# A decoder layer on eight cores: the first value matrix loaded in four column pieces in place of two

## What was changed

One entry of the table `LOADS` is changed, the number of pieces in which value 0 is loaded. Each piece is 128 rows of 2 KB where it was 128 rows of 4 KB, and it has a semaphore of its own, so value 0 takes four DMA issues where it took two. The matmul of chunk c waits for `parts[c * len(parts) // DC]`.

```diff
-LOADS = {("own_kv", 0): 1, ("own_q", 0): 4, ("value", 0): 2, ("key", 0): 2}
+LOADS = {("own_kv", 0): 1, ("own_q", 0): 4, ("value", 0): 4, ("key", 0): 2}
```

## The computation

```python
x = x + attn(layernorm(x), w_qkv, w_o)              # 32 heads of 16, causal, rotary
# cross-attention
n   = rmsnorm(layernorm(x), ln_weight)
h_q = (n   @ w_q.T).reshape(b, lq, 32, 128)         # w_q, w_k, w_v: 4096 x 512
h_k = (ctx @ w_k.T).reshape(b, lk, 32, 128)
h_v = (ctx @ w_v.T).reshape(b, lk, 32, 128)
p   = softmax(mask(h_q @ h_k.T + position_bias))
x   = x + (p @ h_v).reshape(b, lq, 4096) @ w_out.T
# last layer
x = x + layernorm(x) @ sum(alphas * bases).T
```

## Baseline

| what | before |
| --- | --- |
| time, median of 3 runs | 162.32 us (162.07 to 163.27) |
| span of the profiled execution, slowest core (core 5) | 161.2 us |
| spans of the eight cores | 158.6 to 161.2 us |
| PE busy | 154.7 us (96%) |
| DVE busy | 119.9 us (74%) |
| ACT busy | 82.3 us (51%) |
| DMA packets, bytes | 10957, 40.60 MB |

### One profiled run, no edit

The page is one execution under the profiler, slowest core; times in us unless marked ns, Lnnn a source line. Parts: engine busy times, 40 slices in busy tenths (PEclk is TensorE's granted clock), DMA queues, the critical chain, the costliest instruction groups (busy, mean ns, idle before and its releaser), DMA issues.

```text
span 161.2 us, 2926 instructions; the slowest of 8 cores (158.6 to 161.2 us)
## 1 busy us (share of the span) xinstructions
PE 154.7 (96%) x1131; PEld 135.8 (84%) x1131; DVE 119.9 (74%) x196; ACT 82.3 (51%) x209; POOL 4.5 (3%) x14
## 2 busy tenths in 40 slices
PE   7999799999999999999999999999999999999993
PEld 7853487988677798999898998898999999997892
DVE  1345144888897997976879979977979796788972
ACT  3104208868995902439283079291057564769210
POOL 2300000000000012000000000000000000000010
PEclk9999999999999999999999999999999999999999
DMA  5999999999999999999999999999978910000001
GB/s 158 108 372 263 327 333 331 327 305 348 320 312 323 355 331 311 274 316 343 352 328 349 318 281 366 342 344 307 340 258 258 348 59 0 0 0 0 0 4 65
DMA packets 10957, 40.60 MB, mean 252 GB/s; under 512 B 1344, under 2 KB 4672, under 8 KB 6976
## 3 DMA queue, kind: packets, MB, share of 16 engines
q1 hardware_dynamic: 10944, 40.42, 77.2%
HBM read 40.15 MB, written 0.26 MB: 251 GB/s over the span
## 4 chain that ended last, share of the span: by engine, by line
PE 79%; DMA 10%; SPq 4%; DVE 4%; issue 1%; DVEq 0%
PE psum L800 32%; DMA raw<-in_key 10%; PE psum L778 9%; PE psum L779 8%; PE psum L780 8%; PE psum L763 5%; PE psum L949 5%; PE psum L987 4%; SPq L269 2%; PE psum L842 1%; SPq L265 1%; PE psum L860 1%; DVE probsT L519 1%; SPq L288 1%; DVE probs L511 1%
## 5 line engine op out<-in xcount | busy, mean ns | idle before, releaser
L490 DVE TENSOR_TENSOR split_lo<-raw,split_hi 128x1024 fp32r<-128x1024 f32 x32 | 37.9, 1216 | 1.8 <-ACT split_hi L340 1.7
L340 ACT ACTIVATE split_hi<-raw 128x1024 fp32r<-128x1024 f32 x32 | 32.3, 1047 | 0.0
L800 PE MATMUL psum<-ctx,raw 128*128 128x128 f32 x256 | 31.0, 276 | 1.2 <-DMA raw<-in_key 1.2
L800 PEld LDWEIGHTS psum<-ctx,raw 128*128 128x128 f32 x256 | 29.7, 192 | 2.0 <-DMA raw<-in_key 1.0
L800 PE MATMUL psum<-xT,raw 128*128 128x128 f32 x256 | 29.9, 275 | 0.0
L800 PEld LDWEIGHTS psum<-xT,raw 128*128 128x128 f32 x256 | 29.4, 192 | 0.2
L372 ACT ACTIVATE xprobs<-xprobs,xnmax 128x128 f32<-128x128 f32 x32 | 12.5, 391 | 30.0 <-DVE xnmax L539 30.0
L349 ACT ACTIVATE probs<-probs,nmax 128x128 f32<-128x128 f32 x32 | 12.4, 389 | 7.6 <-DVE nmax L513 7.5
L511 DVE TENSOR_TENSOR probs<-psum,causal 128x512 f32<-128x512 f32 x8 | 5.5, 687 | 9.7 <-PE psum L842 9.7
L778 PE MATMUL psum<-split_hi,head_hi 128*128 128x512 f32 x28 | 12.3, 438 | 0.0
L778 PE MATMUL psum<-split_hi,cT_hi 128*128 128x512 f32 x28 | 12.1, 431 | 0.0
(11 more groups left out here) (132 smaller groups left out, 231.2 us busy)
## 6 DMA issues: line engine op xcount, KB each, us to landing
raw<-in_query SPq DMA_DIRECT2D x8, 1024.0 KB, 11.0
raw<-in_out SPq DMA_DIRECT2D x8, 1024.0 KB, 10.0
raw<-in_key SPq DMA_DIRECT2D x7, 1024.0 KB, 13.1
raw<-in_value SPq DMA_DIRECT2D x7, 1024.0 KB, 12.9
pos<-in_pos SPq DMA_DIRECT2D x8, 256.0 KB, 11.2
raw<-in_own_q SPq DMA_DIRECT2D x4, 256.0 KB, 8.0
raw<-in_value SPq DMA_DIRECT2D x2, 512.0 KB, 9.4
raw<-in_key SPq DMA_DIRECT2D x2, 512.0 KB, 13.1
```

The source lines that it names most:

```text
L340: nc.scalar.activation(half_of(split_hi, PLACE[m] % SPLIT, half), half_of(raw, slot(m), half), ACT.Copy).then_inc(s_hi, 1)
L490: nc.vector.tensor_tensor(half_of(split_lo, PLACE[m] % SPLIT, half), half_of(raw, slot(m), half), half_of(split_hi, PLACE[m] % SPLIT, half ...
L800: ins = nc.tensor.matmul(dst[:, h * P:(h + 1) * P], weights, rows[:, c, :], start=c == 0, stop=c == DC - 1)
```

## On the chip

Change in run time: +0.65%.

The changed kernel is slower: 163.89 us (median of 17 runs) against 162.73 us for the kernel before (17 runs taken alongside), a ratio of 1.0065 with a 95% interval of 1.004 to 1.009. The medians are of all runs; the ratio leaves out the few in which part of the chip ran at a lower granted clock, which is why it is not quite the quotient of the medians.

What follows compares the result with a forecast made beforehand. TensorE, busy for nearly the whole span, was taken as the bound. On the slowest core 0.49 us gained at value 0 was lost again waiting for key 0, sum nothing: 162.2 us, range 161.2 to 163.4 us.

Steps and rivals of the forecast that it cites:

- That the waits for key 0 and key 1 are what ends last here: Slowest core, first 25 us: after value 0, TensorE waits 0.78 us for key 0 and 0.38 us for key 1.
- Neither transfer is made smaller or moved ahead: Slowest core: key 0 and key 1 transfers stay unchanged, so 0.49 us gained at value 0 is lost waiting for key 0.
- A first piece of half the size gives back perhaps 0.4 us: Core 3, start of value 0: perhaps half of the 0.85 us wait returns, as far as key 0 is there early.
- The two more issues are mostly hidden: DMA queue: two more issues delay the keys' issue by up to 1.26 us, mostly hidden as the queue is ahead.
- The other side: Slowest core: later issue and smaller rows not hidden, both keys land 1.26 us later, 163.6 us; slower by over 1%: 0.13.

## Afterwards

### Why the prediction was wrong

The forecast was 162.2 us and no change; the time was 163.89 us, 0.65% slower than before and above the range of 161.2 to 163.4 us. It did stay within 1%, as was held likeliest. About 0.4 us of the miss is not the change's: the forecast was built on 162.32 us for the kernel before, which measured 162.73 us beside the changed one. The ratio of 1.0065 on 162.32 us gives 163.4 us.

**The main cause.** In four column pieces, each transfer reads 2 KB out of every 8 KB row of value 0 in HBM, and the first of these transfers read slowly. Their packets of 2 KB took 181, 112, 88 and 88 ns in the first to the fourth piece, and 85 to 86 ns in all four when each piece was contiguous in HBM. The mean rate of a core from 11 to 13 us fell from 319 to 218 GB/s with the DMA engines fully busy. Value 0 was whole at 16.8 us for 15.9 us, and key 1, behind it in the same queue, landed at 23.9 us for 22.7 us. TensorE began key 2 at 29.39 us for 28.58 us, and from there both kernels take 131.3 us to the end (means of the eight cores). With the same four pieces, issues and packets, but each piece contiguous in HBM in a tensor of its own, the rate was 403 GB/s and the time 162.59 us against 163.11 us for the kernel before on that chip, a ratio of 0.998.

**That the waits for key 0 and key 1 are what ends last here: right.** On the slowest core before, these waits are 0.78 and 0.38 us. Seven of eight cores of the changed kernel have such a wait, where two had one. Nor had TensorE any slack later: it reached key 2 0.81 us later, and the mean span grew by 0.82 us.

**"Neither transfer is made smaller or moved ahead", so a gain at value 0 is lost again in a longer wait for key 0 and the sum is nothing: this step failed.** It took the time of the keys' landing as given. The keys stand behind value 0 in one queue, and when value 0 is read at a lower rate they land later: key 0 was whole 1.1 us later and key 1 landed 1.2 us later. The term of the sum for the transfer itself was put at nothing. It measured 0.9 us at value 0 and 0.8 us at the start of key 2.

**"A first piece of half the size gives back perhaps 0.4 us": wrong on average.** It came on core 3, where value 0 started 0.93 us earlier. Over the eight cores, the first 256 KB landed at 14.46 us, and the first 512 KB had landed at 14.43 us. With contiguous pieces it does come: 13.52 us.

**"The two more issues are mostly hidden": right.** Over the eight cores the issue of key 1 started 1.2 us later and ended at the same time, 11.7 us. The contiguous pieces, with all four issues, lose no time. With value 0 in one piece, one issue fewer than before, key 1 moves by 0.05 us only.

**The other side** was named as both keys landing 1.26 us later and 163.6 us. The keys did land 1.1 and 1.2 us later, and part of the reason given, the smaller rows, was on the right track. But the 1.26 us were the time of two more issues, which are hidden, and the smaller rows had no price of their own. That the size fits is luck. At 163.6 us this side lies within 1%, so the chance of 0.13 for over 1% did not cover it, and the upper bound of the range was set below it.

**What is shown of the short runs, and what is not.** Packets of 2 KB are not slow as such: from 11 to 13 us the cores moved 400 to 403 GB/s with them when the piece was contiguous or its runs lay 4 or 10 KB apart, each in a tensor of its own. With the distance of 8 KB in such a tensor it was 276 GB/s and 3.65 us to the whole of value 0, for 2.6 to 2.9 us. So the distance slows value 0, but it does so only in the first pieces: at the same distance the packets of the third and fourth took 86 to 94 ns. Why the first pass over the rows is slow and a later one is not, no run shows. That it makes the whole loss of time is not shown. With the 8 KB distance in its own tensor the ratio was 1.005 (1.002 to 1.008), between that of the contiguous pieces, 0.998 (0.994 to 1.002), and that of the changed kernel, 1.0065, and touching both intervals. The mean span over the executions was 160.20 us (before on that chip: 159.85), for 160.05 us contiguous (before: 159.93) and 160.68 us changed. In a pair on one chip, one profiled execution each, key 1 landed at 23.77 us with the own tensor and at 24.97 us with the changed kernel, though both have the 8 KB distance. So part of the loss goes with the place of value 0 in the large tensor of all values, or with something that no run separates. How the memory maps its addresses no run shows either.

Nor is the landing of value 0 the whole account. When it is read fast, a slow stretch comes during key 0 instead (255 GB/s from 15 to 17 us with contiguous pieces, 372 in the changed kernel), and key 1 then lands at 23.4 us with the time still as before. With the chunks interleaved in two issues of 2 KB runs, value 0 was only 0.2 us late, the loss came at key 0, and the ratio was 1.0078. In all the runs with 2 KB packets, key 1 landed at 23.2 to 25.0 us, and with longer ones from 128 partitions at 22.7 to 22.8 us. Why the slow stretch behind value 0 exists stays open.

### What to carry to other kernels

A load cut into column pieces reads the same bytes in another order. Before splitting it, ask what runs each piece reads in memory and at what distance, and lay each piece out contiguously, which here took the first piece from 1.8 to 0.6 us behind the transfer ahead of it. A piece that is to land early is worth nothing if the queue behind it slows down: the wait that ended last here was for two matrices that the change did not touch.

Find the point behind which all variants take the same time, and compare the moment at which each reaches it. Here that is the start of key 2, 131.2 to 131.3 us before the end in all seven kernels profiled at a clock of 0.99 or more, and it says more than the landing of the piece that was changed.

When a finer split gives no gain in a DMA-bound stretch, try the coarser one: value 0 in one piece did as well as in two (0.9973, interval 0.9943 to 1.0002), although TensorE waits for all of it. Its mean core was 0.4 us slower than before, but the cores lay closer together, and the metric is the slowest core.

### What the runs showed of the hardware

- Runs of 2 KB at a distance of 8 KB: 1 MB was whole 3.7 to 4.3 us after the transfer ahead of it. In a tensor of their own, the same runs took 2.8 us at 4 KB, 2.9 us at 10 KB and 2.6 us contiguous. At 4 KB inside the tensor of all values, in two issues, it was 3.6 us.
- In four pieces with runs 8 KB apart, the packets of 2 KB are slow in the first pieces only: 181, 112, 88 and 88 ns in the changed kernel, 132, 120, 94 and 86 ns in a tensor of its own. With the contiguous pieces it was 85 to 86 ns throughout.
- Full DMA engines say nothing of the rate: the share is 1.00 to 1.07 in stretches of 182 GB/s and of 405 GB/s.
- Transfers to 64 of the 128 partitions were slow: with value 0 in four of them, the cores moved 214 GB/s from 15 to 17 us, and that kernel was the slowest at 1.0135.
- From 24 to 40 us a core moved 333 GB/s before and 339 GB/s in the changed kernel, means of the eight. The Trainium skill, in "HBM Reference", "Specifications (TRN2)", puts a core's share of its memory at about 358 GB/s when both cores of a pair stream, and the traces agree to within 7%. It also says that a core alone can go above its share. Here stretches of 2 us at about 400 GB/s were seen on every core with contiguous pieces (397 to 407 GB/s), each followed within 4 us by one well below it (219 to 299 GB/s). Each core's trace counts time from its own start, so these do not show whether both cores of a pair streamed at that moment.
